# Transposes of a normalized tile by DMA in place of TensorE, in a fused graph network and mixture-of-experts kernel

## The diff under test

SP issues two `dma_start_transpose` for a tile, one for each part, from the normalized tile in SBUF to the buffer of the transposed tile, in A (tiles 1 to 9), B, C, N and D_ (tiles 0 to 7). Tile 0 of A and tiles 8 and 9 of D_ stay on TensorE. TensorE waits for the DMA's semaphore (`s_turn`, 32 for a tile) ahead of a product, and the layer norm's writer waits for it before it overwrites the source. SP waits for the low part, and for the product that read the buffer two tiles earlier. The transposes by TensorE and the copies out of PSUM are taken out there. Apart from this, `code` and `winbase` are gone: VectorE adds the window's offset to the ramp and compares with `key` in one instruction, and GpSimd no longer shifts the keys.

```diff
-def flow(loop, load, store, again):
+def flow(loop, load, store, again, turn):
-    load(2, 0), store(0, 0)
+    load(2, 0), turn(1, 0), store(0, 0)
     with loop(0, 2) as r:
-        load(r + 2, 1), store(r, 1), again(r + 1, 0)
-        load(r + 3, 0), store(r + 1, 0), again(r + 1, 1)
-    load(4, 1), store(2, 1), again(3, 0)
+        load(r + 2, 1), turn(r + 1, 1), store(r, 1), again(r + 1, 0)
+        load(r + 3, 0), turn(r + 2, 0), store(r + 1, 0), again(r + 1, 1)
+    load(4, 1), turn(3, 1), store(2, 1), again(3, 0)
...
-def flow_late(loop, load, store, again, ahead):
+def flow_late(loop, load, store, again, ahead, turn, turn_n):
-    load(2, 0), load(2, 1), store(0, 0)
+    load(2, 0), turn(1, 0), load(2, 1), turn(1, 1), store(0, 0)
     with loop(0, 2) as r:
-        load(r + 3, 0), store(r, 1), again(r + 1, 0)
-        load(r + 3, 1), store(r + 1, 0), again(r + 1, 1)
-    store(2, 1), again(3, 0), ahead(0), store(3, 0), again(3, 1), store(3, 1), again(4, 0), again(4, 1), ahead(1)
-    store(4, 0), store(4, 1)
+        load(r + 3, 0), turn(r + 2, 0), store(r, 1), again(r + 1, 0)
+        load(r + 3, 1), turn(r + 2, 1), store(r + 1, 0), again(r + 1, 1)
+    turn(4, 0), store(2, 1), again(3, 0), ahead(0), turn(4, 1), store(3, 0), again(3, 1)
+    turn_n(0, 0), store(3, 1), again(4, 0), again(4, 1), ahead(1)
+    turn_n(0, 1), store(4, 0), store(4, 1)
...
-            def codes(w):
...
-                g.tensor_scalar(code[:, w % 3, :], key[:], winbase[0:EP, w:w + 1], None, ALU.add).then_inc(s_code, 1)
...
+            def turn(j, hi, lo, out):
+                for part, y_ in enumerate((hi, lo)):
+                    sp.dma_start_transpose(out[part], y_).then_inc(s_turn[j], 16)
+
+            def turn_a(t):
+                j = t % 2
+                sp.wait_ge(A.lo, t + 1)
+                sp.wait_ge(A.ev, 4)
+                if t > 1:
+                    sp.wait_ge(A.mm, t - 1)
+                turn(j, yh[:, j, :], yl[:, j, :], [yT[:, j, part] for part in range(2)])
+
+            turn_a(1)
             for t in range(NT):
+                if t + 2 < NT:
+                    turn_a(t + 2)
                 sp.wait_ge(s_A_add, t + 1)
                 sp.dma_start(rows(x1_d, t), xt[:, t, 0:H]).then_inc(s_A_st[0 if t < 6 else 1], 16)
...
+            def turn_b(i, j):
+                t = 2 * i + j
+                sp.wait_ge(B.lo, B.m + t + 1)
+                if not (isinstance(t, int) and t < 2):
+                    sp.sem_inc(s_tick, 1)
+                    sp.wait_ge(s_read, t - 1)
+                    sp.sem_inc(s_tick, 1)
+                turn(j, byh[:, j, :], byl[:, j, :], [btT[:, j, part] for part in range(2)])
...
+            def turn_c(i, j):
+                t = 2 * i + j
+                sp.wait_ge(C.lo, C.m + t + 1)
+                sp.sem_inc(s_tick, 1)
+                if isinstance(t, int) and t < 2:
+                    sp.wait_ge(s_read, NT + t - 1)
+                else:
+                    sp.wait_ge(C.mm, t - 1)
+                sp.sem_inc(s_tick, 1)
+                turn(j, tile_of(nm[:, 0], t), tile_of(nm[:, 1], t), [btT[:, j, part] for part in range(2)])
...
+            def turn_n(i, j):
+                t = 2 * i + j
+                sp.wait_ge(N[0].lo, N[0].m + t + 1)
+                sp.sem_inc(s_tick, 1)
+                sp.wait_ge(s_turn[j], TURN_N[j] + 32 * i)
+                sp.sem_inc(s_tick, 1)
+                turn(j, tile_of(nm[:, 0], t), tile_of(nm[:, 1], t),
+                     [tile_of(tb[:, part].rearrange("p k t n -> p t k n"), t) for part in range(2)])
...
             def store_h(i, j):
                 sp.wait_ge(D_.lo, D_.m + 2 * i + j + 1)
+                sp.sem_inc(s_tick, 1)
+                if not (isinstance(i, int) and i == late):
+                    if not (isinstance(i, int) and i == 0):
+                        sp.wait_ge(D_.mm, 2 * i + j - 1)
+                        sp.sem_inc(s_tick, 1)
+                    turn(j, dyh[:, j, 0, :], dyh[:, j, 1, :], [dyT[:, j, part] for part in range(2)])
                 sp.dma_start(rows(h_d, 2 * i + j), dyh[:, j].rearrange("p a n -> p (a n)")).then_inc(s_h[j], 16)
...
             def products(t):
                 j = t % 2
-                pe.wait_ge(A.ev, 2 * t + 4)
+                if t == 0:
+                    pe.wait_ge(A.ev, 4)
+                else:
+                    pe.wait_ge(s_turn[j], 32 * ((t + 1) // 2))
...
                     window(w)
-                    if w == WINDOWS[t][0] and t + 1 < NT:
-                        turn_a(t + 1)
...
-            with pe.Fori(0, 3) as d:
+            with pe.Fori(0, 5) as d:
                 tile_hop(last, 1, 1, d, ring)
-            turn_b(0, 0, 6)
-            tile_hop(last, 1, 1, 3, ring)
-            turn_b(0, 1, 6)
-            tile_hop(last, 1, 1, 4, ring)
...
             def own0(i, j):
                 t = 2 * i + j
-                pe.wait_ge(C.ev, 2 * (C.m + t) + 4)
+                pe.wait_ge(s_turn[j], TURN_C[j] + 32 * (i + 1))
...
-            trailing(lambda a_, b_, _: pe.Fori(a_, b_), lambda i, j: neighbours(0, i, j), turn_n)
-            own(S1, wb, 0, 1)
-            pe.wait_ge(N[0].ev, 2 * (N[0].m + NT) + 2)
+            trailing(lambda a_, b_, _: pe.Fori(a_, b_), lambda i, j: neighbours(0, i, j), none)
+            pe.wait_ge(s_ws1, KT)
+            for j in range(2):
+                pe.wait_ge(s_turn[j], TURN_N[j] + 32)
+                own(S1, wb, 0, j)
+            for j in range(2):
+                pe.wait_ge(s_turn[j], TURN_D[j])
...
             def ln(t):
                 s.wait_ge(A.aff, 1 + sum(t >= t1 for _, t1 in BATCHES))
+                if t == 2:
+                    s.wait_ge(A.tr, 1)
+                elif t > 2:
+                    s.wait_ge(s_turn[t % 2], 32 * ((t - 1) // 2))
...
-            def edge_marks(chunk, n, dst, j):
-                at = code[:, j, bass.ds(chunk, n)]
+            def edge_marks(chunk, n, dst, w):
+                at = key[:, bass.ds(chunk, n)]
                 for c in range(n):
-                    ins = v.tensor_scalar(dst[c], iotaw[:], at[:, c:c + 1], None, ALU.is_equal)
+                    ins = v.tensor_scalar(dst[c], iotaw[:], float(NT * CW * w), at[:, c:c + 1], ALU.add, ALU.is_equal)
                 return ins
...
-            chained(step.loop, [(out_c, 0), (stats_d, 0), (evac_d, 1), (route, 2)], tail, 2 * (1 + LINKS + 3), early=first_low)
+            chained(step.loop, [(out_c, 0), (stats_d, 0), (route, 2)], tail, 2 * (1 + LINKS + 3), early=first_low)
```

More of the change, by code:

```diff
@@ L160, in chained @@
     tail()
-def flow(loop, load, store, again):
-    load(2, 0), store(0, 0)
+def flow(loop, load, store, again, turn):
+    load(2, 0), turn(1, 0), store(0, 0)
     with loop(0, 2) as r:
-        load(r + 2, 1), store(r, 1), again(r + 1, 0)
-        load(r + 3, 0), store(r + 1, 0), again(r + 1, 1)
-    load(4, 1), store(2, 1), again(3, 0)
+        load(r + 2, 1), turn(r + 1, 1), store(r, 1), again(r + 1, 0)
+        load(r + 3, 0), turn(r + 2, 0), store(r + 1, 0), again(r + 1, 1)
+    load(4, 1), turn(3, 1), store(2, 1), again(3, 0)
     for i in (3, 4):
-        store(i, 0), again(i, 1), store(i, 1)
+        if i == 3:
+            turn(4, 0)
+        store(i, 0), again(i, 1)
+        if i == 3:
+            turn(4, 1)
+        store(i, 1)
         if i == 3:
             again(4, 0)
-def flow_late(loop, load, store, again, ahead):
-    load(2, 0), load(2, 1), store(0, 0)
+def flow_late(loop, load, store, again, ahead, turn, turn_n):
+    load(2, 0), turn(1, 0), load(2, 1), turn(1, 1), store(0, 0)
     with loop(0, 2) as r:
-        load(r + 3, 0), store(r, 1), again(r + 1, 0)
-        load(r + 3, 1), store(r + 1, 0), again(r + 1, 1)
-    store(2, 1), again(3, 0), ahead(0), store(3, 0), again(3, 1), store(3, 1), again(4, 0), again(4, 1), ahead(1)
-    store(4, 0), store(4, 1)
+        load(r + 3, 0), turn(r + 2, 0), store(r, 1), again(r + 1, 0)
[3 more added lines that the diff above has]
+    turn_n(0, 1), store(4, 0), store(4, 1)
 def trailing(loop, work, tr, per=0):
@@ L330, in build @@
         yh = sb("yh", [TP, 2, D], F16)
-        code = sb("code", [EP, 3, NCH + GV + 1], F32)
-        winbase = sb("winbase", [P, NWIN], F32)
+        key = sb("key", [EP, NCH + GV + 1], F32)
+        sb("to_191228", [EP, 2 * (NCH + GV + 1) + NWIN], F32)
         sb("to_191552", [P, 226], F32)
@@ L347, in build @@
         sb("to_212032", [P, 400], F32)
-        key = sb("key", [EP, NCH + GV + 1], F32)
-        sb("to_zero", [EP, 5, NCH + GV + 1], F32)
+        sb("to_zero", [EP, 6, NCH + GV + 1], F32)
         sb("to_winlo", [EP, NT * WIN // 2], F32)
@@ L484, in build, with __init__ @@
         class LN:
-            def __init__(self, n, dmas=1, x=0, stats=0, ln=0, turns=0):
+            def __init__(self, n, dmas=1, x=0, stats=0, ln=0, turns=0, on_pe=0):
                 self.dmas = dmas
                 self.x0, self.r, self.n, self.m = x, stats, ln, turns
+                self.e = on_pe
```

(97 more changed lines are left out.)

8 lines of the change are left out of this document (removed).

## The computation

```python
x = x + gnn(layernorm(x), W1, b1, Wg, bg, src, dst)           # concat(x1, gnn after 4 hops), x1 = ln(x) @ W1 + b1
x = x + ffn(layernorm(x), W, Wp, bp, sim, temp, Wd*, Wu*)     # x @ W.T + low-rank part of the best of 4 ranks
h = relu(ln(x) @ W_self0 + mean(ln(x)) @ W_neigh0 + b0)       # mean over the edges that end at a node
x = x + h @ W_self1 + mean(h) @ W_neigh1 + b1
scores = softmax(ln(x) @ router_w.T)                          # then 8 experts: 1024 -> 512 -> 1024, gated
x = x + experts(ln(x), scores)
```

## Baseline

| | before |
|---|---|
| median of 3 runs | 1536.62 us |
| profiled execution, its time | 1533.59 us |
| profiled execution, its span | 1532.0 us |
| TensorE busy | 1463.6 us (96%) |
| VectorE busy | 910.6 us (59%) |
| ScalarE busy | 588.8 us (38%) |
| GpSimd busy | 384.1 us (25%) |
| SP's DMA queue | 118.42 MB |

### Profiler output for the unedited kernel

How to read it: one execution, slowest core, us unless ns; L and a number is a source line. 1 busy time by engine, 2 the same in 40 slices (tenths; PEclk the granted TensorE clock), 3 DMA queues, 4 the chain that set the end, 5 groups by cost and what they waited for, 6 DMA issues and landing times.

```text
span 1532.0 us, 30009 instructions
## 1 busy us (share of the span) xinstructions
PE 1463.6 (96%) x9131; PEld 770.0 (50%) x9131; DVE 910.6 (59%) x2039; ACT 588.8 (38%) x803; POOL 384.1 (25%) x399
## 2 busy tenths in 40 slices
PE   6799999999999999999999999999999988999996
PEld 5344454545445545444554454445544545656653
DVE  7888879686978887542342222223336577567542
ACT  4677757373524554221111221001112123655552
POOL 5444320202201110000676000810012211243232
PEclk9999999999999999999999999999999998999998
DMA  6000010000244333221422112531033355888963
GB/s 262 22 22 16 14 42 14 24 3 27 74 151 143 123 132 132 108 82 42 140 80 79 45 41 71 186 113 42 0 107 128 123 197 163 253 235 261 286 170 57
DMA packets 57414, 161.37 MB, mean 105 GB/s; under 512 B 6908, under 2 KB 8395, under 8 KB 57336
## 3 DMA queue, kind: packets, MB, share of 16 engines
q1 hardware_dynamic: 45176, 118.42, 21.4%
q0 software_dynamic: 12160, 41.95, 10.6%
HBM read 118.40 MB, written 41.94 MB: 105 GB/s over the span
## 4 chain that ended last, share of the span: by engine, by line
PE 70%; DVE 14%; issue 7%; ACT 3%; POOL 2%; DVEq 1%; DMA 1%; ACTq 0%; SPq 0%; POOLq 0%
PE ps L1297 27%; PE ps L1369 11%; PE ps L1508 7%; PE ps L1528 5%; PE ps L1188 3%; PE ps L1190 3%; PE ps L1189 3%; PE ps L1116 2%; PE ps L595 2%; DVE bstat L550 1%; PE ps L1534 1%; PE ps L1496 1%; ACT th L1608 1%; DVE hm L1985 1%; PE ps L1217 1%
## 5 line engine op out<-in xcount | busy, mean ns | idle before, releaser
L1297 PE MATMUL ps<-wa,tb 128*128 128x512 f16 x960 | 210.1, 379 | 4.3 <-issue 4.1
L1369 PE MATMUL ps<-adj,nm 128*128 128x384 f16 (+2 forms) x960 | 169.6, 340 | 1.6 <-DVEq L2312 1.6
L1188 PE MATMUL ps<-gp,hop 128*128 (+1 forms) x400 | 151.6, 379 | 0.8 <-DVE gn L2061 0.8
L1189 PE MATMUL ps<-gp,hop 128*128 (+1 forms) x400 | 151.6, 379 | 0.0
L1190 PE MATMUL ps<-gp,hop 128*128 (+1 forms) x400 | 151.6, 379 | 0.0
L1297 PEld LDWEIGHTS ps<-wa,tb 128*128 (+1 forms) x960 | 92.8, 98 | 114.5 <-issue 5.4
L1369 PEld LDWEIGHTS ps<-adj,nm 128*128 x960 | 93.9, 98 | 77.2 <-issue 2.1
L1728 ACT ACTIVATE tb<-cx 128x384 f32 (+1 forms) x48 | 26.8, 559 | 259.1 <-DVE cx L2302 259.1
L1297 PE MATMUL ps<-wa,hop 128*128 128x512 f16 x480 | 105.3, 379 | 2.4 <-DVEq L2240 2.4
L1297 PE MATMUL ps<-wb,hop 128*128 128x512 f16 x480 | 105.1, 379 | 0.0
L1297 PE MATMUL ps<-wb,tb 128*128 128x512 f16 x480 | 103.9, 379 | 0.7 <-DVEq L2326 0.7
(11 more groups left out here) (403 smaller groups left out, 2459.0 us busy)
## 6 DMA issues: line engine op xcount, KB each, us to landing
w_st<-in_ew SPq DMA_DIRECT2D x16, 2048.0 KB, 11.1
self_d<-cr SPq DMA_DIRECT2D x20, 512.0 KB, 2.9
cr<-self_d SPq DMA_DIRECT2D x20, 512.0 KB, 4.1
stage<-in_wn POOLq DMA_DIRECT2D x16, 512.0 KB, 3.9
x_d<-cr SPq DMA_DIRECT2D x10, 512.0 KB, 3.8
cx<-x_d SPq DMA_DIRECT2D x10, 512.0 KB, 3.6
cr<-x_d SPq DMA_DIRECT2D x10, 512.0 KB, 4.0
out<-cr SPq DMA_DIRECT2D x10, 512.0 KB, 2.7
```

The lines of the kernel that those rows point to most:

```text
L1188: pe.matmul(acc, wh, gh, start=(s_ == 0), stop=False, skip_group_check=True)
L1189: pe.matmul(acc, wh, gl, start=False, stop=False, skip_group_check=True)
L1297: ins = pe.matmul(ps[:, b + c, :], lhs(part, k), w[:, w_, k, c * 512:(c + 1) * 512], start=(k == 0 and part == 0 and w_ == 0), stop=(last ...
L1369: ins = pe.matmul(ps[:, 6 + j, 0:n], nm[:, part, s_, bass.ds(f * P, P)], adj[:, s_, t0 * TP:t0 * TP + n], start=first, stop=(s_ == NT - 1 ...
```

## On the chip

Faster: a run takes 2.2% less time than it did.

The changed kernel takes 1500.24 us (median of 4 runs, 1499.31 to 1501.35) beside 1535.19 us of the kernel before on the same chip (1531.90 to 1537.14): ratio 0.9775, 95% interval 0.9754 to 0.9796. The profiled execution took 1499.6 us, with a span of 1497.5 us, 34.5 us under the one before.

The account below looks back on a forecast made before the run. The prediction took TensorE to bound the kernel wherever the change acts. It summed 1536.6 - 5 (first stage) - 43 (other transposes) + 5 (stage entries) to about 1494 us, range 1472 to 1548.

Parts of the forecast that it names:

- 47 tiles' transposes are worth about 54 us of TensorE: All stages with changed tiles: all 50 tiles' transposes cost 57.1 us of busy TensorE, so removing 47 saves about 54 us.
- TensorE bounds the kernel wherever the change acts: Dense and cross layers: products of 48 matmuls follow one another with only a tile's transposes between them.
- Some 11 us were counted there: Dense layer: some 11 us of gain were forecast from its ten tiles' transposes leaving TensorE.
- A group that waits for a late part, 2.15 us in place of 1.06, is in the 57 us: Tiles waiting for their low half: the group stretches from 1.06 to 2.15 us, already included in the 57 us.
- Half of the first stage's 11.4 us, 5 us: First stage: VectorE is nearly as busy, so only half of its 11.4 us of transposes counts, 5 us.
- The edge marks lie off the path: GpSimd's shifted keys go; they lie off the path but for a few waits of the first stage.
- A pair of DMA transposes takes 4 to 7 us and fits under a product: SP's queue: a tile's two 256 KB transposes take 4 to 7 us, landing while the next 10.5 us product runs.
- The rival: Later stages: transposing under half the plain rate, a pair takes 13 us, the kernel about 1590 us; slower had chance 0.26.
- Some 5 us in all lost at the entries of the stages: Entry of each stage: some microseconds lost although the transposes fit under a product, say 5 us in all.
- 5 and 43, less 5: Whole kernel: 5 us gained in the first stage, some 43 from the rest, 5 lost at stage entries.

## Afterwards

### Why the prediction was right in its direction, and wrong in three of its sizes

The forecast was 1494 us, from 1536.6 us, and the measured time 1500.2 us, from 1535.2. **The main cause of the measured gain is that TensorE's list of work got shorter in stages that TensorE bounds.** With 28 groups of transposes put back there as idle work, unread and uncopied, the kernel took 1514.4 us, and the three stages in question (self product, neighbour product, router) lost 17.7 of the 26.1 us that they had gained. With the first stage's nine tiles back on TensorE, and their copies back on ScalarE and VectorE, it took 1507.9 us, which doesn't part the two.

- *47 tiles' transposes are worth about 54 us of TensorE.* This is the step that failed: a mis-sized term. It took 47 fiftieths of the transposes' busy time, 57.1 us. A group of 16 shows 1.06 us busy, but the next product starts 0.89 us after the group's first transpose, so that 0.17 us of the group's busy time run under the product. The neighbour product before:

```profile
838.49 1.06 PE L595 MATMUL ps<-ident,nm 128*128 128x128 f16 x16
839.38 10.52 PE L1297 MATMUL ps<-wa,tb 128*128 128x512 f16 x48
```

By starts 47 groups are some 42 us. The Trainium skill, page "TensorE: Matmul & The Clock Gate", section "Wait — 56ns, not 53.3ns?", gives 55.6 ns from start to start for a matmul of 128 columns at full clock; 16 of them make an estimated 0.89 us, and the trace agrees with its 0.89 us.

- *TensorE bounds the kernel wherever the change acts.* It doesn't in the dense layer. Some 11 us were counted there and 2.7 came; with eight groups put back the kernel took 1500.5 us, no more than without them, and two tiles of the layer took 30.0 us either way. VectorE's gate, which TensorE waits for before each tile's small transpose, sets the pace.
- *A group that waits for a late part, 2.15 us in place of 1.06, is in the 57 us.* Only its 1.1 us are: a tile with such a group took 13.0 in place of 11.26 us. The self product, with three of them among eight groups, gained 11.3 us; the stretch of the neighbour product, with ten groups and none of these, 6.4 us. With the transposes on the DMA engines a late part holds up nobody: the pair has a whole product's time to land.
- *Half of the first stage's 11.4 us, 5 us.* It gave 8.4 us between the traces and 7.7 us when undone alone. *The edge marks lie off the path*: right, the kernel took 1499.2 us with the old marks.
- *A pair of DMA transposes takes 4 to 7 us and fits under a product.* Right: a typical pair lands in 4.5 to 5 us, and TensorE waited 0.3 us for all of them in the router, not at all in the dense and cross layers, and some 4 us in the first stage. The rival was a transposing transfer at under half the rate of a plain one, so that a pair takes 13 us and the kernel 1590. Its premise came near: by what they occupy, they run at about half (below). Its price doesn't follow from it: a plain 512 KB landed in 2.9 to 4.1 us, twice that is 6 to 8 us, and that too fits under a product of 10.5 us.
- *Some 5 us in all lost at the entries of the stages.* That this came near is luck. No entry waited for a pair; what the entries lost was TensorE's clock, some 4.7 us in the dense layer and the self and neighbour products (below). Another 5.2 us were given back behind the router's last product. SP issues in order, two transposes hold it for 2.9 us, and the last tile's residual load behind them landed 3 us after the product was done; the other 2 us follow behind, 1.5 of them in the choice of nodes, where the clock was lower. With that load issued ahead of the pair the kernel took 1496.2 us. With all residual loads ahead it took 1499.4 us: the end was 5.1 us shorter, but an early pair, now behind a load, landed late, and with the lower clock of the product behind it the router took 5.6 us more.

In sum: 8.4 in the first stage, 31.3 in the others (the clock's loss is in it), less 5.2 behind the last product, is 34.5 us between the traces; forecast were 5 and 43, less 5. No run parts the 2.5 us at the end of the hops, where two of the dense layer's groups stood.

### What to carry to other kernels

Take a work item's worth on a pipelined engine from start to start, not from its busy time, and only in the stages where another engine doesn't set the pace; a group of idle instructions, put in without waits, asks a stage that question directly, and its answer is net of what such a group changes besides, here the clock. Moving work to the queue of an engine that issues in order delays what stands behind it there: look for the one transfer that ends last, and put it ahead. Moving more than that one moved the wait.

### What the runs showed of the hardware

**A transposing transfer occupies the DMA engines about twice as long as a plain one of its size.** SP's queue before, from the page (packets, MB, share of 16 engines):

```profile
q1 hardware_dynamic: 45176, 118.42, 21.4%
```

That is 21.4% of 1532.0 us, 328 us for 118.42 MB, 361 GB/s while busy. After, 31.4% of 1497.5 us is 470 us: 142 us more for 24.65 MB, 173 GB/s, in 99,264 more packets. With the 18 transposes of the first stage back on TensorE it is 29.4% of 1506.0 us, 443 us: 27 us less for 4.72 MB, 172 GB/s, and so the same for each transpose, 1.5 us of the engines. The Trainium skill, page "Advanced Engine Details and Errata", section "X-Bar Transpose (TRN2)", has transposing DMAs as fast as regular ones, 350 to 400 GB/s; for parts of 128x1024 float16 from SBUF to SBUF these traces show about half, and the measurement decides. To landing the gap is smaller: 2.7 to 3.6 us for 256 KB beside 2.5 and 3.3 us for the two plain stores of that size. A transpose also holds SP longer, 1.2 to 1.4 us for each instruction beside 0.35 us for a plain load.

**Without the transposes the clock fell at entries of stages where it had not.** The entry of the neighbour product before, in stretches of 5 us (stretch, length, busy time of PE, PEld, DVE, ACT, POOL, granted clock, DMA share, GB/s):

```profile
815.00:820.00 5.00, 2.93 (x15) 1.20 (x14) 2.29 (x3) 0.63 (x1) 3.82 (x5) 1.00 0.32 105
820.00:825.00 5.00, 5.00 (x25) 2.28 (x24) 0.00 (x0) 0.00 (x0) 4.13 (x4) 1.00 0.29 55
```

and after:

```profile
790.00:795.00 5.00, 2.93 (x11) 1.02 (x9) 3.38 (x3) 0.63 (x1) 3.99 (x4) 0.83 0.34 105
795.00:800.00 5.00, 5.00 (x21) 2.08 (x20) 0.00 (x0) 0.00 (x0) 3.96 (x5) 0.83 0.29 98
```

and with the idle groups back in the self product, the neighbour product and the router:

```profile
795.00:800.00 5.00, 2.93 (x16) 1.27 (x14) 1.88 (x3) 0.69 (x2) 4.00 (x4) 1.00 0.18 73
800.00:805.00 5.00, 5.00 (x25) 2.26 (x24) 0.11 (x1) 0.00 (x0) 4.17 (x3) 1.00 0.29 105
```

TensorE idled 2.07 us ahead of the product in all three, behind 84.8 us of unbroken work, and only in the second did part of the stretch run at the lower of the two levels, 1.2 in place of 2.4 GHz: ten products took 105.45 us, where the next self product's ten took 103.76. That is some 1.7 us. All six traces without transposes in these products show 105.45 us here; the two with them, useful or idle, kept their clock. At the router's entry, behind the same 2.07 us, three of the six lost it and three did not, so there the place moves from one execution to another.

The entries of the dense layer (clock 0.66 in the 5 us from 465 us on, a product of 12.07 in place of 10.53 us) and of the self product (105.25 in place of 103.76 us) lost some 1.5 us each, but there TensorE had also idled longer than before: 3.14 in place of 2.24 us, and 1.77 in place of 0.77. Longer idle time does not settle it either: with the old marks the self product's entry kept its clock behind 1.78 us. Why an idle time of the same length costs the clock in one execution and not in another stays open.
